# Key rows and step sums of an attention pass over edges: 32 of 128 partitions moved always, 96 by transfers predicated on a flag of the group

**Trace summary.** The page is one execution under the profiler, slowest core; times in us unless marked ns, Lnnn a source line. Parts: engine busy times, 40 slices in busy tenths (PEclk is TensorE's granted clock), DMA queues, the critical chain, the costliest instruction groups (busy, mean ns, idle before and its releaser), DMA issues. The chain is left out here.

```text
span 6220.7 us, 49383 instructions
## 1 busy us (share of the span) xinstructions
PE 2805.5 (45%) x12855; PEld 1635.6 (26%) x12907; DVE 3674.9 (59%) x8221; ACT 1717.3 (28%) x4386; POOL 3281.9 (53%) x3188
## 2 busy tenths in 40 slices
PE   4344000454466665799000399100130006787858
PEld 3312000321143332444000144000020003566635
DVE  8995645487757776544664442333454336777862
ACT  2263000132226664211233221233320002333422
POOL 0002777477757777000777500677637773777740
PEclk9787555755578877899555699655565558999979
DMA  0002555356645555233666533466536563999930
GB/s 9 1 1 94 184 196 192 133 190 205 203 140 174 184 183 195 91 153 129 206 209 211 202 130 142 165 211 207 176 104 210 206 208 111 340 350 366 333 89 21
DMA packets 379858, 1065.94 MB, mean 171 GB/s; under 512 B 74258, under 2 KB 162612, under 8 KB 333012
## 3 DMA queue, kind: packets, MB, share of 16 engines
q1 hardware_dynamic: 213586, 595.68, 25.0%
q0 software_dynamic: 164688, 466.32, 24.7%
q10 hardware_dynamic: 1330, 0.99, 0.0%
HBM read 541.40 MB, written 521.29 MB: 171 GB/s over the span
## 5 line engine op out<-in xcount | busy, mean ns | idle before, releaser
L790 POOL DMA_INDIRECT out_of<-table,index x936 | 987.6, 1055 | 420.6 <-issue 276.0
L790 POOL DMA_INDIRECT rows<-table,index x728 | 744.1, 1022 | 303.9 <-issue 217.5
L790 POOL DMA_INDIRECT rows<-typed_table,index x520 | 513.1, 987 | 535.5 <-DVE index L813 377.4
L790 POOL DMA_INDIRECT y<-typed_table,index x312 | 320.5, 1027 | 536.5 <-DVE index L813 441.8
L825 DVE SCALAR_TENSOR_TENSOR y<-y,by_source_anew,out_of 128x256 f32<-128x256 f32 x897 | 437.7, 488 | 263.3 <-DMA out_of<-table,index 234.0
L3082 POOL DMA_INDIRECT qv<-qv_table,index x416 | 449.4, 1080 | 170.8 <-issue 123.2
L1460 PE MATMUL bank<-x,marks 128*128 128x416 f16 x1664 | 393.1, 408 | 187.5 <-DVE marks L1520 187.5
L1473 ACT ACTIVATE marks<-hot_block,x 128x128 f16<-128x128 f16 x1248 | 369.7, 386 | 222.4 <-DVE hot_block L1031 222.4
L2126 PE MATMUL bank<-weights,turned_y 128*128 128x512 f32 x800 | 355.8, 594 | 5.5 <-ACT turned_y L2186 5.5
L1933 PE MATMUL bank<-weights,out_of 128*128 128x512 f32 x800 | 349.2, 594 | 13.1 <-DVE weights L1978 13.1
L807 ACT ACTIVATE rows<-rows,by_target_weight 128x256 f32<-128x256 f32 x520 | 214.4, 494 | 473.2 <-DMA rows<-typed_table,index 473.2
(11 more groups left out here) (586 smaller groups left out, 7177.6 us busy)
## 6 DMA issues: line engine op xcount, KB each, us to landing
states<-y SPq DMA_DIRECT2D x156, 1024.0 KB, 4.6
typed_table<-staged SPq DMA_DIRECT2D x400, 256.0 KB, 2.0
states<-state SPq DMA_DIRECT2D x78, 1024.0 KB, 4.5
states<-out_of SPq DMA_DIRECT2D x78, 1024.0 KB, 4.2
wide_states<-y SPq DMA_DIRECT2D x52, 1088.0 KB
near<-k_rows SPq DMA_DIRECT2D x416, 128.0 KB
out_of<-table,index POOLq DMA_INDIRECT x936, 3.0
rows<-table,index POOLq DMA_INDIRECT x728, 2.9
```

Of the source, the lines that this page charges most:

```text
L790: pool.indirect_dma_start(out=rows[h][:, u * D:(u + 1) * D], out_offset=None, in_=table, in_offset=bass.IndirectOffsetOnAxis(ap=index[h][: ...
```

**Timings so far.**

- time, median of 3 runs: 6235.31 us (6225.19 to 6235.44)
- profiled execution, its own time: 6222.43 us
- its span: 6220.7 us
- busy PE, PEld, DVE, ACT, POOL: 2805.5, 1635.6, 3674.9, 1717.3, 3281.9 us
- granted TensorE clock, mean: 0.718
- all transfers: 1065.94 MB, mean 171 GB/s
- `near<-k_rows`, SyncE: 416 transfers of 128.0 KB
- `wide_states<-y`, SyncE: 52 transfers of 1088.0 KB
- `qv<-qv_table`, GpSimd: 416 gathers, 1080 ns each on the engine (mean)
- attention pass, first key issue to last expansion: 5277.5 to 5907.2 us

**Task.**

```python
h = layernorm(triplet_h, ln_attn_g, ln_attn_b)
qkv = (h @ Wqkv + bqkv).reshape(n, 3, H, DH)        # n 3125, H 8, DH 32
q = qkv[:, 0] * SCALE
k = qkv[:, 1]
v = qkv[:, 2]
scores = jnp.einsum('ehd,ehd->eh', q[src], k[dst])  # 53125 edges
m = jax.ops.segment_max(scores, dst, num_segments=n)
e = jnp.exp(scores - m[dst])
s = jax.ops.segment_sum(e, dst, num_segments=n)
sa = e / s[dst]
he = (v[src] * sa[:, :, None]).reshape(-1, D)       # D 256
agg = jax.ops.segment_sum(he, dst, num_segments=n)
```

**Modification.** Each step's window load and each group's store is cut at partition 32: the first 32 rows always move, the other 96 by a second transfer with a condition, a flag of the group. The flag is worked out on the chip: it is 1 where some step of the group has more than 32 key rows in use. Transfers whose flag is 0 leave their destination as it was, so two things are blanked ahead: the two `near` buffers by VectorE memsets ahead of the first load of the pass, and the 96 far rows of every step in `wide_states` by 13 transfers of zeros (43.5 MB in all), issued beside the permutation of the edges, whose block waits for them. Semaphore counts double, since each load and store now is two transfers.

```diff
@@ -566,7 +566,22 @@
         hot_step = buffer(stack, nc, "hot_step", body * STEPS, FP16)
         hot_block = buffer(stack, nc, "hot_block", body * P, FP16)
         marked_piece = buffer(stack, nc, "marked_piece", body * P, FP16)
-        with phase(nc, "block_made", "hot", "marked", "used") as (block_made, hot, marked, used), nc.Block() as block:
+        blank = buffer(stack, nc, "blank", 4 * ROW)
+        with phase(nc, "block_made", "hot", "marked", "used", "emptied", "stored") as (block_made, hot, marked, used, emptied, stored), nc.Block() as block:
+            if blanked is not None:
+                far = blanked[NEAR * STEPS:, :].rearrange("(l k u) d -> k l u d", k=STEPS // 32, u=32).rearrange("k l (j u) d -> k l j (u d)", u=4)
+
+                @block.gpsimd
+                def _(pool):
+                    pool.memset(blank[:], 0.0).then_inc(emptied, 1)
+
+                @block.sync
+                def _(sp):
+                    sp.wait_ge(emptied, 1)
+                    for k in range(STEPS // 32):
+                        sp.dma_start(far[k], blank[0:P - NEAR, :].unsqueeze(1).broadcast_to([P - NEAR, 8, 4 * ROW])).then_inc(stored, 16)
+                    sp.wait_ge(stored, 16 * (STEPS // 32))
+
             @block.vector
             def _(dve):
                 def make(g, h):
...
@@ -2589,6 +2604,7 @@
 GROUPS_T = STEPS // FEW
 WINDOW_ROWS = ROWS + P
 MANY = 3
+NEAR = 32
 
 
 class StepOrder:
...
@@ -2606,6 +2622,7 @@
         self.source, self.window = by_target.row, by_source.row
         self.compact, self.step_in = sb("compact", TILES), sb("step_in", TILES, I32)
         self.place, self.chain_row = sb("place", TILES, I32), sb("chain_row", TILES, I32)
+        self.wide = env.code[:].bitcast(I32)[:, 0:GROUPS_T]
 
     def room(self, stack):
         def sb(name, cols, dt=FP32):
...
@@ -2695,7 +2712,12 @@
         then(nc.vector.tensor_tensor(out=total[:], in0=total[:], in1=env.bank[3][:, 0:STEPS], op=ALU.subtract))
         then(nc.vector.tensor_scalar(out=total[:], in0=total[:], scalar1=-1.0, scalar2=None, op0=ALU.add))
         nc.vector.tensor_tensor(out=self.window[:], in0=total[:], in1=env.bank[4][:, 0:STEPS], op=ALU.add).then_inc(settled, 1)
-
+        dve.wait_ge(settled, 1)
+
+        then(nc.vector.tensor_tensor(out=quiet[:], in0=total[:], in1=self.window[:], op=ALU.subtract))
+        then(nc.vector.tensor_tensor(out=quiet[:], in0=quiet[:], in1=env.bank[3][:, 0:STEPS], op=ALU.add))
+        then(nc.vector.tensor_scalar(out=quiet[:], in0=quiet[:], scalar1=float(NEAR), scalar2=None, op0=ALU.is_ge))
+        then(nc.vector.tensor_reduce(out=self.wide, in_=bulk(quiet[:], GROUPS_T), axis=AX.X, op=ALU.max))
         then(nc.vector.tensor_scalar(out=quiet[:], in0=env.bank[3][:, 0:STEPS], scalar1=0.0, scalar2=None, op0=ALU.is_equal))
         then(nc.vector.tensor_scalar(out=self.link[:], in0=env.bank[4][:, 0:STEPS], scalar1=-1.0, scalar2=1.0, op0=ALU.mult, op1=ALU.add))
         then(nc.vector.tensor_tensor(out=self.link[:, 1:], in0=self.link[:, 1:], in1=quiet[:, 0:STEPS - 1], op=ALU.mult))
...
@@ -3090,18 +3112,27 @@
 
             @block.sync
             def _(sp):
+                wide_of = {}
+
                 def fetch(g, h):
                     _, rows = nc.values_load_multi_w_load_instructions(
                         steps.window[0:1, g * FEW:(g + 1) * FEW], engines=[mybir.EngineType.SP], min_val=0, max_val=ROWS - 1,
                         skip_runtime_bounds_check_because="a window starts at the number of distinct target nodes before its step")
+                    wide_of[g] = sp.value_load(steps.wide[0:1, g:g + 1], min_val=0, max_val=1)
                     for u in range(FEW):
-                        sp.dma_start(near[h][:, u * D:(u + 1) * D], k_rows[bass.ds(rows[u], P), :]).then_inc(windowed[h], 16)
+                        sp.dma_start(near[h][0:NEAR, u * D:(u + 1) * D], k_rows[bass.ds(rows[u], NEAR), :]).then_inc(windowed[h], 16)
+                    for u in range(FEW):
+                        sp.dma_start(near[h][NEAR:, u * D:(u + 1) * D], k_rows[bass.ds(rows[u] + NEAR, P - NEAR), :], cond=wide_of[g]
+                                     ).then_inc(windowed[h], 16)
 
                 blocks = states.rearrange("(l u) d -> l (u d)", u=STEPS)
 
                 def store(g, h):
+                    wide = wide_of.pop(g)
                     sp.wait_ge(kept, (g + 1) * FEW)
-                    sp.dma_start(blocks[:, g * (FEW * ROW):(g + 1) * (FEW * ROW)], staged[h]).then_inc(stored[h], 16)
+                    cols = slice(g * (FEW * ROW), (g + 1) * (FEW * ROW))
+                    sp.dma_start(blocks[0:NEAR, cols], staged[h][0:NEAR]).then_inc(stored[h], 16)
+                    sp.dma_start(blocks[NEAR:, cols], staged[h][NEAR:], cond=wide).then_inc(stored[h], 16)
 
                 def do(g, b, i):
                     if below(g, GROUPS_T - 1):
...
@@ -3110,12 +3141,13 @@
                         fetch(g + 1, (b + 1) % 2)
                     if at_least(g, 2):
                         store(g - 2, b % 2)
+                sp.wait_ge(blanked, 2)
                 fetch(0, 0)
                 over_groups(do)
                 for g in (GROUPS_T - 2, GROUPS_T - 1):
                     store(g, g % 2)
                 for h in range(2):
-                    sp.wait_ge(stored[h], GROUPS_T // 2 * 16)
+                    sp.wait_ge(stored[h], GROUPS_T // 2 * 32)
 
             @block.tensor
             def _(pe):
...
@@ -3132,7 +3164,7 @@
                 def expand(g, b, k, i):
                     h = b % 2
                     if k == 0:
-                        pe.wait_ge(windowed[h], (uses(i, b, 2) + 1) * (16 * FEW))
+                        pe.wait_ge(windowed[h], (uses(i, b, 2) + 1) * (32 * FEW))
                     if k % 2 == 0:
                         pe.wait_ge(hot_kept, 2 * g + k // 2 + 1)
                     if k >= 2 or at_least(g, 1):
...
@@ -3232,7 +3264,7 @@
                     for u in steps_of:
                         act.wait_ge(summed, FEW * g + u + 1)
                         if u == 0 and at_least(g, 2):
-                            act.wait_ge(stored[h], uses(i, b, 2) * 16)
+                            act.wait_ge(stored[h], uses(i, b, 2) * 32)
                         nc.scalar.copy(staged[h][:, u * ROW:(u + 1) * ROW], env.bank[2 + u % 2][:, 0:ROW]).then_inc(kept, 1)
 
                 early, late = range(FEW // 2), range(FEW // 2, FEW)
...
@@ -3333,6 +3365,8 @@
                             weigh(g - 1, b - 1, k)
                         if below(g, GROUPS_T - RING + 1):
                             look(g - 1 + RING, b - 1)
+                for h in range(2):
+                    nc.vector.memset(near[h][:], 0.0).then_inc(blanked, 1)
                 for b in range(RING):
                     look(b, b)
                 make_hot(0, 0)
...
```

More of the change, by code:

```diff
@@ L212, in _, with edge_order @@
                 then(nc.vector.tensor_scalar(out=env.piece[:], in0=other[:], scalar1=-OTHER_MIDDLE, scalar2=None, op0=ALU.add))
-def edge_order(nc, env, order, target, given):
+def edge_order(nc, env, order, target, given, wide_states):
     col_a1, col_b = env.col_a1, env.col_b
@@ L494, in edge_order, with node_ends @@
         counting.close()
-        node_ends(nc, env, order, place, rank)
-def node_ends(nc, env, order, place, rank):
+        node_ends(nc, env, order, place, rank, wide_states)
+def node_ends(nc, env, order, place, rank, wide_states):
     with ExitStack() as inner:
@@ L541, in _, with permute @@
                 then(nc.vector.tensor_scalar(out=order.end_block[:], in0=l_blk[:], scalar1=-1.0, scalar2=None, op0=ALU.add))
-        order.place_edges(nc, env, place, blk, stp)
+        order.place_edges(nc, env, place, blk, stp, wide_states)
         permute(nc, env, n_blk, n_stp, order.some, TILES, 1)
         segments(nc, env, order)
-def permute(nc, env, blk, stp, piece, tiles, group):
+def permute(nc, env, blk, stp, piece, tiles, group, blanked=None):
     body = RING * group
@@ L707, with place_edges @@
 class BySource(Order):
-    def place_edges(self, nc, env, place, blk, stp):
-        permute(nc, env, blk, stp, env.piece, STEPS, 4)
+    def place_edges(self, nc, env, place, blk, stp, wide_states):
+        permute(nc, env, blk, stp, env.piece, STEPS, 4, blanked=wide_states)
         with phase(nc, "step") as (step,), nc.Block() as block:
@@ L3040, in attention_pass @@
         names = ["indexed", "hot_made", "hot_up", "hot_kept", "expanded", "multiplied", "scored", "spread_marks", "mark_up", "mark_kept", "score_up", "scanned", "scan_back",
-                 "topped", "differed", "raised", "weighed", "summed", "kept", "looked", "held"] \
+                 "topped", "differed", "raised", "weighed", "summed", "kept", "looked", "held", "blanked"] \
             + [f"gathered{b}" for b in range(RING)] + [f"windowed{h}" for h in range(2)] + [f"stored{h}" for h in range(2)]
@@ L3044, in attention_pass @@
```

(6 more changed lines are left out.)

**Forecast.** The prediction took full DMA engines to bound the attention pass, then SyncE's queue at 10.5 us a group: some 70 us saved, 8 us of small costs added, zeros hidden, so minus 60 us to 6175 us, range 6125 to 6270 us.

**Outcome.** Change in run time: -0.41%.

The changed kernel takes 6207.31 us (median of 14 runs, 6195.41 to 6232.30) against 6236.74 us before (14 runs, 6225.19 to 6246.12). The ratio is 0.9959, with an interval of 0.9948 to 0.9970: faster by 0.41%. It goes by the means of the runs, which lie 26 us apart (the medians 29), where minus 60 us was forecast. The profiled execution has a span of 6199.5 us, 21.2 us less than the 6220.7 of before.

What follows compares the result with a forecast made beforehand.

Steps and rivals of the forecast that it cites:

- the mechanism that was forecast first: Attention pass: with narrow groups the full DMA engines stop being the limit and TensorE's 80.6 us of key-row waits come free.
- which engine sets a group once the transfers don't: Attention pass: SyncE would set a group at 10.5 us, 1.4 us less in each of 52, some 70 us saved.
- SyncE's queue: Attention pass: plain issues at 0.5 us, predicated 0.6, register loads and stores about 1.5, estimated at 10.5 us a group.
- GpSimd's floor: Attention pass: GpSimd, busy 76 of 100 us, was counted among engines whose floor is near 10 us a group.
- The way in which the time was to end slower: Attention pass: skipped issues over 1 us, or issues at 0.76, SyncE 14 us a group, about 6330 us; slower 0.24.
- The zeros were to hide: Step permutation, some 160 us from 346 us on: blanking writes of 43.5 MB, about 120 us at 364 GB/s, should hide.
- The small costs: Two memsets ahead of the first fetch, one on GpSimd and four VectorE instructions: an estimated 8 us added.

**Why the direction was right and the size wrong.**

The change does make the kernel faster, by the mechanism that was forecast first: transfers filled the DMA engines (364 GB/s, share 1.02), narrow groups take that load away (239 GB/s, share 0.79), and TensorE's waits for key rows fall from 80.6 to 5.5 us. The forecast was 60 us less, 6175 us; measured were 6207.31 against 6236.74 us, ratio 0.9959, some 26 us by the means. On a second chip the same kernel came to 0.9971 of before.

**The step that failed: which engine sets a group once the transfers don't.** The prediction named SyncE's queue at 10.5 us a group and put GpSimd's floor below it, from a busy share of 76 in 100. That gave 1.4 us times 52 groups, or 70 us. GpSimd's busy time leaves out 0.30 us behind each of its gathers of query and value rows, in which nothing holds it and it still issues nothing. From start to start a gather takes 1.25 us, and one in each group is held up by VectorE's comparison and takes about 1.7 us busy instead of 0.95; a product of two SBUF tiles on VectorE holds up another until it takes about 1.26 us. That makes 11.1 us a group, and the pass went from 621.3 to 577.9 us, 43 less and not 70. The page of before had it: gathers of 449.4 us busy and 170.8 us idle, 123.2 of it put down to no other engine; the busy time and these 123.2 make 573 us of a pass of 621. Only the 47.7 us that GpSimd waited for indices could be won. With six gathers a group instead of eight the pass fell to 530.8 us, which shows that GpSimd sets it. With the comparison left out it fell to 534.1 us, and the gathers' busy time from 451.8 to 405.9 us: 0.9 us of each group, most of it the gather held up by the comparison.

**SyncE's queue was put too long, and did not matter.** A plain issue was put at 0.5 us and a predicated one at 0.6, which no trace had shown yet; plain ones took 0.48 to 0.53 us and skipped ones 0.34. In the group shown the issues took 7.3 us together. The sum itself was added up wrong: nine plain issues (8 loads and a store) at 0.5, nine predicated at 0.6 and 1.5 us for the register loads and stores make 11.4 us and not 10.5. With 11.4 the same reasoning would have saved some 0.55 us a group, 29 us in the pass and some 20 in all. That would have lain near the measured gain, but by luck, for it is another engine's row that takes 11.1 us. With all predicated transfers left out the pass took 575.2 us, within 3 us. The way in which the time was to end slower, a skipped transfer that costs over 1 us of the queue, did not come about.

**The zeros were to hide and do not.** The 43.5 MB of zeros, which blank the rows that narrow stores leave out, would take 120 us at 364 GB/s, beside a permutation of 160. They moved at 278 GB/s with a tail at less than half of that, and the step behind waits for them. Added alone to the kernel before, they make it slower by 0.28% (interval 0.17 to 0.39%), some 17 us, and in six profiled executions with them that wait was 6.5 to 20.4 us against 2.0 without. The rate of the pass, where reads and writes are mixed, was taken for a stream of writes alone. The small costs were put at 8 us and came to about 7: the two memsets ahead of the first load take 1.77 us each and 3.9 with what lies between, the four VectorE instructions that work out the flag 2.1, and GpSimd's memset 1.0.

**A part of the gain behind the pass was not counted.** When GpSimd sets the pass, its 25 lookups at the end of the pass run less beside the last groups: the first starts 7 us ahead of the last expansion instead of 17, the last one 24 us behind it instead of 15, and the next stage starts 9.1 us later against the pass. So of the 43.4 us in the profiled execution 9.1 are lost at the end and 13.1 at the start. Of these 13.1, 4.5 are the longer wait for the zeros, 3.9 the memsets, 2.1 the four instructions for the flag, and 2.6 lie in stages that the change doesn't touch and stay unassigned. Those stages vary by several us from one profiled execution to the next: with the zeros alone added, a step that waited 12.4 us longer was followed by a pass that began only 9.7 us later.

**Half of the change brings the gain.** With the key rows split and the sums stored whole, without zeros, the pass takes 576.4 us and the whole 0.9958 (0.9941 to 0.9974) of before. So the split stores, for which the zeros are written, give the pass nothing: it needs only to come out from under the DMA engines' limit, and the key rows do that alone (a DMA share of 0.97 at 314 GB/s, with GpSimd's row as full as before). That this kernel beats the full change as a whole would follow from the price of the zeros, but is not shown: the intervals of the two overlap.

The main cause of the measured outcome: the pass lost its limit in the DMA engines and met GpSimd's row of gathers 43 us lower (621.3 to 577.9 us), and some 17 of these 43 us are paid back. In the profiled execution 9.1 us of the loss lie behind the pass, in lookups that no longer hide, and the rest ahead of it, in the wait for the zeros, the memsets and the flag. How the loss divides in the mean of the runs is not shown.

**What to carry to other kernels.**

Before a saving is summed, lay each engine's instructions start to start in the stretch: an engine with a busy share of 76 to 78% can be full, when its idle time is nearly all "issue", the same 0.30 us behind each instruction. When a wait goes away, what can be won is at most the smallest of the other engines' real idle times, here the 47.7 us in which GpSimd waited for anything at all; 43 were won. Work that is moved to a stretch where an engine is idle is free only if it ends within the stretch at the rate of its own kind, so look for a row with that kind of transfer before taking the best rate of another stage.

**What the runs showed of the hardware.**

- A GpSimd gather of 128 rows costs its queue 1.25 us from start to start, 0.95 busy, with 1086 ns the mean of 416. The Trainium skill, Perfetto Trace Analysis, section GPSIMD Engine Instruction, advises to time such instructions by the start-to-start spacing of neighbours and not by the reported duration; here the 0.30 us between them is what the busy share hid.
- A gather that starts while VectorE compares two tiles of SBUF ends 0.82 us after the comparison, so it loses 0.96 us in the group shown (1.91 instead of 0.95 us busy) and 0.75 in the mean of 49. Of 103 gathers that started under a product with one operand in PSUM none was held.
- A predicated transfer that is skipped takes 73 ns on SyncE and 0.34 us of its queue with what lies between two of them, against 316 ns and 0.48 to 0.53 us for one that moves 32 rows. Without all 468 the pass was 2.7 us shorter.
- Thirteen transfers of zeros, 43.5 MB from SBUF to HBM, ran at 278 GB/s at a DMA share of 0.91, where the mixed traffic of the pass before ran at 364 GB/s at 1.02.
- From 5350 to 5850 us TensorE's granted clock was 0.91 to 0.96 of 2.4 GHz in the kernel before and 1.00 in the changed one. In the pass before, TensorE waited 80.6 us for key rows, up to 5.8 us at a time; from 5550 to 5650 us it was nearly as busy as after (83.09 against 84.83 us of 100). The mean of the expansion's matmuls over the pass fell from 429 to 401 ns.
